# Third attention: the softmax weights are turned by DMA instead of by TensorE

**Profiler page.** How to read it: one execution, slowest core, us unless ns; L and a number is a source line. 1 busy time by engine, 2 the same in 40 slices (tenths; PEclk the granted TensorE clock), 3 DMA queues, 4 the chain that set the end, 5 groups by cost and what they waited for, 6 DMA issues and landing times.

```text
span 596.9 us, 9974 instructions; the slowest of 8 cores (587.9 to 596.9 us)
## 1 busy us (share of the span) xinstructions
PE 467.0 (78%) x3753; PEld 335.5 (56%) x3753; DVE 393.7 (66%) x813; ACT 293.7 (49%) x605; POOL 243.8 (41%) x272
## 2 busy tenths in 40 slices
PE   2499489998858828378888887759798989957996
PEld 1254277885543312236665665436565958946985
DVE  2446358676678997379999996487942336325776
ACT  1346233644430130179999997727655246313441
POOL 2000254642320350036767666287866220023682
PEclk9999869999878966659999999779999999996999
DMA  8891000002910000880000000000034021000000
GB/s 226 166 350 52 1 0 1 2 1 94 357 45 2 0 0 0 296 347 2 2 3 1 2 4 2 0 0 1 1 117 184 0 90 70 1 0 1 1 2 18
DMA packets 7127, 36.47 MB, mean 61 GB/s; under 512 B 2245, under 2 KB 3317, under 8 KB 5032
## 3 DMA queue, kind: packets, MB, share of 16 engines
q1 hardware_dynamic: 7080, 35.84, 18.1%
HBM read 35.58 MB, written 0.26 MB: 60 GB/s over the span
## 4 chain that ended last, share of the span: by engine, by line
PE 45%; DVE 26%; issue 11%; ACT 8%; POOL 5%; DMA 3%; SPq 1%; DVEq 0%; POOLq 0%
PE ps L363 10%; DVE arena_a L1418 4%; DMA arena_c<-in_a_bv 3%; ACT arena_a L1470 3%; PE ps L1269 3%; PE ps L1197 2%; PE ps L2131 2%; PE ps L2086 2%; PE ps L1519 2%; PE ps L2124 2%; DVE xn L168 2%; PE ps L629 2%; ACT arena_c L1383 2%; PE ps L1066 1%; PE ps L1510 1%
## 5 line engine op out<-in xcount | busy, mean ns | idle before, releaser
L1418 DVE TENSOR_SCALAR_CACHE_REDUCE arena_a<-ps,arena_c 128x1024 bf16<-128x1024 f32 x64 | 83.8, 1310 | 6.3 <-PE ps L1510 2.6
L1470 ACT ACTIVATE arena_a<-ps,arena_c 128x1024 f32<-128x1024 f32 x64 | 76.5, 1195 | 3.4 <-DVE arena_a L1418 3.4
L363 PE MATMUL ps<-arena_c_r 128*128 128x256 f32 (+1 forms) x378 | 70.5, 330 | 0.9 <-DVE arena_c_r L536 0.9
L149 POOL TENSOR_SCALAR var_e<-bn_mv 128x2 f32<-128x2 f32 x8 | 1.5, 193 | 160.4 <-DVE bn_mv L161 160.4
L363 PEld LDWEIGHTS ps<-arena_c_r 128*128 128x128 f32 x378 | 55.7, 208 | 6.2 <-DVE arena_c_r L536 1.1
L1519 PE MATMUL ps<-ident_hf,arena_a 128*128 128x128 f16 x512 | 40.5, 224 | 18.8 <-ACT arena_c L1383 11.2
L1519 PEld LDWEIGHTS ps<-ident_hf,arena_a 128*128 128x128 f16 x512 | 30.8, 100 | 36.9 <-POOL arena_a L1369 28.3
L1510 PE MATMUL ps<-arena_c 128*128 128x512 bf16 x128 | 40.9, 406 | 2.1 <-ACT arena_c L1459 1.1
L1369 POOL TENSOR_SCALAR arena_a<-arena_a,arena_c 128x1024 f32<-128x1024 f32 x32 | 35.9, 1122 | 3.1
L1369 POOL TENSOR_SCALAR arena_a<-arena_a 128x1024 f32<-128x1024 f32 x32 | 33.5, 1047 | 2.5
L1531 PEld LDWEIGHTS ps<-arena_c 128*128 128x128 f16 x512 | 28.7, 96 | 4.6 <-issue 1.3
(11 more groups left out here) (325 smaller groups left out, 1157.0 us busy)
## 6 DMA issues: line engine op xcount, KB each, us to landing
arena_a<-in_m_wa SPq DMA_DIRECT2D x1, 2176.0 KB, 8.5
arena_a<-in_m_wb SPq DMA_DIRECT2D x1, 2176.0 KB, 13.3
arena_b<-in_m_w SPq DMA_DIRECT2D x1, 2176.0 KB, 8.5
ctxT<-in_ctxT SPq DMA_DIRECT2D x1, 2048.0 KB, 11.1
arena_a<-in_m_wa SPq DMA_DIRECT2D x1, 2048.0 KB, 24.9
arena_a<-in_m_wb SPq DMA_DIRECT2D x1, 2048.0 KB, 30.8
arena_a<-in_m_w SPq DMA_DIRECT2D x1, 2048.0 KB, 34.2
arena_a<-in_ctx SPq DMA_DIRECT2D x1, 2048.0 KB, 10.2
```

What stands on the lines that cost most here:

```text
L363: m = nc.tensor.matmul(to, a, b, start=start and n == 0, stop=stop and n == 2, **kw)
L1418: nc.vector.tensor_scalar(scaled, score(i, half), nsq[:, j, h:h + 1], start, ALU.mult, ALU.min, accum_out=bias[:, i % 2, half:half + 1]).t ...
L1470: nc.scalar.activation(part(n, half, ex), score(n, half), ACT.Exp, scale=sq[:, j, h:h + 1], bias=bias[:, n % 2, half:half + 1], accum_out= ...
```

**Starting point.**

| | value |
|---|---|
| time, median of 3 runs | 603.46 us (595.25 to 607.78) |
| the profiled execution's own time | 598.79 us |
| its span on the slowest core | 596.9 us |
| busy over the span: PE / DVE / ACT / POOL | 78% / 66% / 49% / 41% |
| busy from 258 to 368 us, the 32 units: PE / DVE / ACT / POOL | 91.31 / 103.16 / 100.88 / 73.35 us of 110 |
| granted TensorE clock from 310 to 365 us | 1.00 |
| DMA share from 310 to 365 us | 0.01 |

**Reference program.**

```python
def _fq_unsigned(x, axis):
    s = jnp.max(x, axis=axis, keepdims=True) / 255.0
    s = jnp.maximum(s, 1e-08)
    q = jnp.clip(jnp.round(x / s), 0.0, 255.0) * s
    return x + jax.lax.stop_gradient(q - x)
# per head, over the 2048 context positions:
#   p = softmax(q @ k.T * scale);  out = _fq_unsigned(p, -1) @ v
```

**Patch.** The rounded weights leave GpSimd as f16 (1024 + level) in a buffer of their own, `n16`, three units deep. SyncE issues two transposing DMAs per unit, 128x1024 f16 each, from `n16` to `nT`, now also three units deep. The transposes on TensorE and the two copies from PSUM are gone. TensorE takes the product of unit i - 4 at step i (`LAG` = 4); before it was i - 2, with scores made one unit ahead. The space for `n16` and the third `nT` is the end of arena B; the output weights of layer 3's attention (`a3_wo`, 2048 KB), which stood there, are loaded after part 5 and waited for at their use.

```diff
-            nT = take([2, CTILES, P], F16)
+            LAG, DEPTH = 4, 3
+            far = carve(B, A3_LATE_AT, B_WORDS)
+            n16 = far([DEPTH, CT], F16)
+            nT = [take([CTILES, P], F16), take([CTILES, P], F16), far([CTILES, P], F16)]
...
                 for half, level in enumerate((first[:, j, h:h + 1], LEVELS)):
                     eng.wait_ge(em, HALVES * n + half + 1)
-                    x = part(n, half, ex)
-                    nc.gpsimd.tensor_scalar(x, x, level, MAGIC_LOW, ALU.mult, ALU.add).then_inc(nm[half], 1)
-
-            def turned(n, half):
+                    after(eng, a2_turned[n % DEPTH], 32 * (n // DEPTH))
+                    nc.gpsimd.tensor_scalar(n16[:, n % DEPTH, half * HALF:(half + 1) * HALF], part(n, half, ex), level, float(BASE), ALU.mult, ALU.add
+                                            ).then_inc(nm[half], 1)
+
+            def sync(sp):
+
                 c = CTILES // 2
-                return nT[:, n % 2, half * c:(half + 1) * c, :].rearrange("p c q -> p (c q)").bitcast(F32)
-
-            def copied_first(eng, n):
-                eng.wait_ge(tt, HALVES * n + 1)
-                after(eng, pv, n - 1)
-                nc.vector.tensor_copy(turned(n, 0), ps[:, NT, :]).then_inc(ta[0], 1)
-
-            def copied_second(eng, n):
-                eng.wait_ge(tt, HALVES * n + 2)
-                after(eng, pv, n - 1)
-                nc.scalar.activation(turned(n, 1), ps[:, NT, :], ACT.Copy).then_inc(ta[1], 1)
+                for n in range(N):
+                    after(sp, pv, n - DEPTH + 1)
+                    for half in range(HALVES):
+                        sp.wait_ge(nm[half], n + 1)
+                        nc.sync.dma_start_transpose(nT[n % DEPTH][:, half * c:(half + 1) * c, :], n16[:, n % DEPTH, half * HALF:(half + 1) * HALF]
+                                                    ).then_inc(a2_turned[n % DEPTH], 16)
+
+            sync_after[4] = sync
...
-                    if half == 0:
-                        after(eng, tt, HALVES * (n - EXS + 1))
-                    else:
+                    after(eng, nm[half], n - EXS + 1)
+                    if half:
...
-                for i in range(N + 1):
-                    if i < N:
-                        exps(i, 0)
-                        exps(i, 1)
-                    if i:
-                        copied_second(eng, i - 1)
-
-                eng.wait_ge(pv, N)
-                scratch = nT[:, 0, :, :].rearrange("p c q -> p (c q)")
+                for i in range(N):
+                    exps(i, 0)
+                    exps(i, 1)
+
+                eng.wait_ge(pv, N - 1)
+                scratch = nT[(N - 2) % DEPTH].rearrange("p c q -> p (c q)")
...
-                    for copies in ta:
-                        eng.wait_ge(copies, n + 1)
+                    eng.wait_ge(a2_turned[n % DEPTH], 32 * (n // DEPTH + 1))
...
-                for i in range(-1, N + 2):
-                    if 0 <= i - 1 < N:
-                        turn(i - 1, 0)
-                    if i + 1 < N:
-                        scores(i + 1, 0)
-                    if 0 <= i - 2:
-                        product(i - 2)
-                    if 0 <= i - 1 < N:
-                        turn(i - 1, 1)
-                    if i + 1 < N:
-                        scores(i + 1, 1)
+                for i in range(N + LAG):
+                    if i < N:
+                        scores(i, 0)
+                    if 0 <= i - LAG:
+                        product(i - LAG)
+                    if i < N:
+                        scores(i, 1)
...
-        a3_in = load(4, sem("a3_weights"), (a3_wk, d["a3_wk"]), (a3_wv, d["a3_wv"]), (a3_wq, d["a3_wq"]), (a3_wo, d["a3_wo"]))
+        a3_in = load(4, sem("a3_weights"), (a3_wk, d["a3_wk"]), (a3_wv, d["a3_wv"]), (a3_wq, d["a3_wq"]))
+        a3_out_in = load(5, sem("a3_out_weights"), (a3_wo, d["a3_wo"]), order=0)
...
                 def result(t):
+                    eng.wait_ge(*a3_out_in)
...
                 if layers_done > done:
+                    if layers_done == 5:
+
+                        sync_after[4](sp)
                     done = int(layers_done)
```

More of the change, by code:

```diff
@@ L1322, in values_turned_scalar @@
                                  ).then_inc(vt_cp, 1)
+        a2_turned = [sem(f"a2_turned_{place}") for place in range(3)]
+        sync_after = {}
+        A3_LATE_AT = 6144
         def l2_attention():
@@ L1335, in l2_attention @@
             BASE = 1024
-            MAGIC_LOW = MAGIC + 0x6400
             EXS = 3
@@ L1339, in l2_attention @@
             ex = hi([EXS, CT])
-            low = ex.rearrange("p a t -> p (a t)").bitcast(F16).rearrange("p (a t b) -> p a t b", a=EXS, b=2)[:, :, :, 0]
             scaled = hi([HALF], BF16)
@@ L1346, in l2_attention @@
             nm = sem("a2_rounded_first"), sem("a2_rounded_second")
-            tt, pv, om = sem("a2_n_turned"), sem("a2_products"), sem("a2_out")
-            ta = sem("a2_n_copied_first"), sem("a2_n_copied_second")
+            pv, om = sem("a2_products"), sem("a2_out")
             on, atr, acp, pr = sem("a2_out_scaled"), sem("a2_out_turned"), sem("a2_out_copied"), sem("a2_result")
-            NT, PVB = 6, 7
+            PVB = 7
             QU = UNITS
@@ L1406, in vector @@
                     nc.vector.tensor_copy(to, src).then_inc(qcp, 1)
[L1407 to L1410, removed]
+                for i in range(N + LAG + 1):
+                    done = i - LAG - 1
+                    if done >= 0 and done % T == T - 1:
+                        h = done // T
+                        eng.wait_ge(pv, done + 1)
                         nc.vector.tensor_copy(ao[:, :, h * E2:(h + 1) * E2], ps[:, PVB, 0:T * E2].rearrange("p (j e) -> p j e", e=E2)
@@ L1419, in vector @@
                                                     accum_out=bias[:, i % 2, half:half + 1]).then_inc(bm, 1)
-                    if 0 <= i - 1 < N:
-                        copied_first(eng, i - 1)
                 eng.wait_ge(nm[0], N)
@@ L1512, in scores @@
                     m.then_inc(sm, 1)
[L1514 to L1520, removed]
                 def product(n):
@@ L1530, in product @@
                         v = a2_vi[:, c, h * E2:(h + 1) * E2]
-                        nc.tensor.matmul(ps[:, PVB, c0:c0 + E2], nT[:, n % 2, c, :], v, start=c == 0, stop=False)
+                        nc.tensor.matmul(ps[:, PVB, c0:c0 + E2], nT[n % DEPTH][:, c, :], v, start=c == 0, stop=False)
                         m = nc.tensor.matmul(ps[:, PVB, c0:c0 + E2], less, v, start=False, stop=c == CTILES - 1)
                     m.then_inc(pv, 1)
-                for i in range(-1, N + 2):
-                    if 0 <= i - 1 < N:
-                        turn(i - 1, 0)
-                    if i + 1 < N:
-                        scores(i + 1, 0)
-                    if 0 <= i - 2:
-                        product(i - 2)
-                    if 0 <= i - 1 < N:
-                        turn(i - 1, 1)
-                    if i + 1 < N:
-                        scores(i + 1, 1)
+                for i in range(N + LAG):
[5 more added lines that the diff above has]
+                        scores(i, 1)
                 eng.wait_ge(on, 1)
@@ L1797, in build @@
         a3_wk, a3_wv, a3_wq, a3_wo = W3([KB, G3 * P]), W3([KB, G3 * P]), W3([KB, H3 * P]), W3([H3, D])
-        a3_in = load(4, sem("a3_weights"), (a3_wk, d["a3_wk"]), (a3_wv, d["a3_wv"]), (a3_wq, d["a3_wq"]), (a3_wo, d["a3_wo"]))
+        a3_in = load(4, sem("a3_weights"), (a3_wk, d["a3_wk"]), (a3_wv, d["a3_wv"]), (a3_wq, d["a3_wq"]))
+        a3_out_in = load(5, sem("a3_out_weights"), (a3_wo, d["a3_wo"]), order=0)
+        assert W3.at[0] - H3 * D == A3_LATE_AT
         K3 = carve(C, 0, C_WORDS)
```

**Predicted.** VectorE was taken to bound the 32 units, ScalarE close behind. Units at about 2.8 us instead of 3.43 save 20 us; 20 - 3 - 3 = 14 us of gain gives 589 us, range 579 to 635.

**Effect.** Faster: a run takes 0.86% less time than it did.

The changed kernel takes 594.5 us (median of 42 runs, 586.91 to 622.4), the kernel before 598.75 us (median of 42, 593.48 to 635.9). The ratio is 0.9914, 95% interval 0.9889 to 0.9940: 0.9% faster, about 5 us. Executions fall into two states, the slower with a lower clock on some cores; ratios compare the faster state only, medians are over all, and the profiled execution (597.87 us, span 596.1 us, cores from 582.1 to 596.1 us) is of the slower, so its total is not compared. The times inside the 32 units hardly differ from core to core, and those are.

What follows compares the result with a forecast made beforehand.

Steps and rivals of the forecast that it cites:

- VectorE is the bound: In the 32 units: VectorE sets the pace, ScalarE close behind; both copies are on the path, the transposes are not.
- The pace of a unit: In the 32 units: 3.43 us falls to about 2.8 us without the copies, if nothing else binds, saving 20 us.
- 3 us for waits on transfers and for the first units: Taken off the gain: waits on transfers, and first units behind the weight loads in the same queue, cost 3 us.
- 3 us for the last unit's way: After the units: from rounding through a DMA to the product takes about 3 us longer than through TensorE and copies.
- The output weights, loaded late, cost nothing: After the units: the output weights, loaded later, have about 100 us until use, so the load costs nothing.
- The strongest way to the other side: Transposing DMAs run serially at 2.8 us or worse: 69 us more, about 672 us; slower by over 2% had 0.32.
- bound of 1.4 us per half: In SyncE's DMA queue: each half's transposing DMA may take 1.4 us if the pace is to hold, little to spare.

**Why the prediction was right in its direction and too large in its size.**

The kernel was forecast at 589 us from 603.46, 14 us or 2.4% faster, and took 594.5 us from 598.75, 0.9% or about 5 us. That lies within the range of 579 to 635, but a change within 2% had been given the least chance, 0.23, and over 2% faster the most, 0.45. That the time missed by only 5.5 us is partly luck: the kernel before was measured 4.7 us lower on 42 runs than on the three that the forecast started from, while the gain was put 9 us too large.

**The main cause, outright.** The change took both PSUM copies off VectorE and ScalarE, and the 32 units fell from 108.2 to 97.0 us. They could have fallen to 90.95 us, which they took with the products in two PSUM banks and transposing DMAs for the first three units only (the later products then read old weights). In the changed kernel these 6.1 us go almost wholly to one wait: in 13 of the 32 units VectorE gets the second half's scores late, because on TensorE they stand behind a product that waits for a PSUM bank. This wait is dear only because TensorE's clock fell to its lower level in most of the stage: it costs 0.54 us each time at a granted clock of 0.50, and 0.07 us where the clock was 1.00. Outside the units, the way from the last minimum to the output's scaling grew by 2.0 us, which leaves 9.1 us. The mean core keeps 8.2 of them (591.8 us in 15 executions before, 583.6 in 27 after), and 1.2 more are lost because the slowest core, whose time counts, now stands 6.2 us over the mean instead of 5.0.

**VectorE is the bound: right.** The prediction said that the copies of 0.685 and 0.583 us are on the path and the transposes on TensorE are not. With the copies gone and the new waits removed, a unit takes 2.89 us instead of 3.43, and VectorE waits for scores only once, 1.4 us at the start. With 16 idle transposes per unit put back on TensorE, and no copies, the units took 98.25 us, 1.2 us more than 97.03, not the 108.2 of before.

**The pace of a unit: this step failed.** The prediction put 2 x (1.31 + 0.083) = 2.79, about 2.8 us, and 20 us of gain. Measured were 97.0 / 31.5 = 3.08 us and 11.1 us of gain. The difference of 0.29 us per unit is 9.1 us and falls into these parts:

- 3.1 us: VectorE's own pace is 2.89 and not 2.79 us per unit, even where no engine keeps it waiting. Between two minima lie about 50 ns more than the two instructions' durations, which their sum leaves out: 340.68 - 339.21 = 1.47 us where the minimum takes 1.34 and the read 0.08. The small copy of a finished head is not a part of it, since it fits into the distance that is there anyway.
- 6.1 us: the wait for the PSUM bank at the lower clock, for which the sum had no term. A head's first product waits until VectorE has copied the last head out of the same bank, and the second half's scores stand behind that product in TensorE's queue. Such a unit took 3.43 us instead of 2.89 at a clock of 0.50, and 2.96 at 1.00. With the full clock in all 13 places the wait would cost 13 x 0.07 = 0.9 us, an estimate from these distances.

The prediction's 3 us for waits on transfers and for the first units did not show in the changed kernel: with the DMAs of all but three units taken away and the single bank kept, the units took 96.8 us, as good as 97.0. There is such a wait, but the bank's wait covers it. With products in two banks the units took 93.6 us, 3.4 less, and the products then waited for late DMAs; with these taken away as well, 90.95 us, another 2.65 less. The first minimum starts at 251.5 us, before at 252.3, so the start behind the weight loads cost nothing.

The bank's wait could have been read from the diff. Before, the scores were made one unit ahead of the minima; the new loop makes them in the same step, with the product in between. The semaphore was the same in both kernels, only the distance changed. Its price could not, as it hangs on the clock. That putting the lead back would remove the wait is argued from the code; the run that removed it used a second bank.

**3 us for the last unit's way: right in kind, 2.0 us measured.** Last minimum to scaling is 10.7 us, before 8.8; with the last units' DMAs gone it is 6.5 us.

**The output weights, loaded late, cost nothing: borne out as far as the runs go.** With that alone moved, the ratio was 1.005 (0.9992 to 1.0108), and the part after the units 216.2 us against 215.3, so a small loss is not excluded. The weights landed 7.4 us after their issue at 374.0 us and were first used at 508.7 us.

**The strongest way to the other side, transposes one after the other at 2.8 us: did not come.** A half holds the queue for 1.31 us, so a unit's two need 2.63 us, under the 2.89 us of VectorE; the 3.4 us to landing overlap with the next issue. The prediction's bound of 1.4 us per half was met with 0.1 us to spare, which no row could tell beforehand.

**What the prediction did not have: TensorE's clock.** It called the transposes off the path and did not ask what their going would do to the clock. The clock fell from 1.00 to 0.57 in the second half of the units, and the scores' mean matmul rose from 406 to 583 ns. The Trainium skill, "TensorE: Matmul & The Clock Gate", section "What's actually happening", says that a hardware block sets the share of clock pulses by how busy TensorE has been recently; the runs agree, since 16 idle transposes per unit bring it to 1.00 beside the same DMAs and it stays at 0.61 to 0.65 with the DMAs of all but three units taken away. The low clock alone costs the units nothing: once the waits were gone they took 90.95 us at 0.68 to 0.76. It costs through the bank's wait, about 5.2 of the 6.1 us by the estimate above. The idle transposes could not win this back, since eight of them stand between the product and the scores that VectorE waits for: with them the distance there is 1.93 us at 1.00, against 1.97 at 0.50 without.

**What stays open.** After the units, the profiled execution of the changed kernel took 220.4 us instead of 215.3 on the mean of the cores. Windows of two of its cores (busy us and count of PE, PEld, DVE, ACT, POOL; then granted clock, DMA share, GB/s), both from 100 to 140 us after the last addition to x_res; the slower core first (222.9 us), then the other (216.6 us):

```profile
473.20:493.20 20.00, 17.85 (x127) 13.80 (x125) 9.29 (x21) 12.21 (x44) 1.83 (x2) 0.75 0.32 119
493.20:513.20 20.00, 20.00 (x136) 18.35 (x136) 8.02 (x17) 7.79 (x29) 0.00 (x0) 0.74 0.00 1
```

```profile
468.30:488.30 20.00, 17.12 (x164) 12.88 (x162) 9.24 (x22) 12.27 (x45) 1.83 (x2) 1.00 0.31 119
488.30:508.30 20.00, 19.95 (x159) 18.12 (x158) 8.95 (x19) 8.69 (x30) 0.00 (x0) 1.00 0.01 2
```

The same code ran at 0.75 on one core and at 1.00 on the other. In steps of 2 us the 0.75 is one stretch of 20 us at 0.50 on the slower core, from 483.2 to 503.2 us. Just before it TensorE was busy 2.03 of 4 us, from 479.2 on; the other core had the same lull, busy 2.04 of 4 us from 474.3 on, and stayed at 1.00. The time is that of the slowest core, so such a stretch on any of eight takes from the gain. Why one core gets it is not settled: with a full clock in the units, by idle transposes ahead of the scores and two banks, two cores still took 222.3 and 223.0 us. In the runs of the experiments this part was 215.9 to 218.0 us on the mean of the cores, each from one execution. Open too is why the core times above leave 7 us (8.2 less 1.2), where the ratio says 5; the 15 executions of the kernel before were taken beside the experiments and not beside the 27.

**What to carry to other kernels.**

When an operation leaves the bounding engine, look for what its schedule hid: write down, for each wait, how many units lie between its two ends before and after, and which instructions stand behind the waiting one in the same queue. Here a semaphore that had cost nothing took 6.1 us, because scores queued behind a product; with a second buffer for the small result the wait is nearly gone, and 3.4 us come back, until the next wait shows. Price such a wait at the clock that the changed kernel will have: taking work off TensorE halved its clock for most of the stage, and the same wait was 0.07 us at one level and 0.54 at the other. A sum of instruction durations is a lower bound of a pace: take the distance from start to start where the engine does not wait, and where waits overlap take both away together, since one alone shows only the outer one.

**What the runs showed of the hardware that was not expected.**

- SyncE's queue issues transposing DMAs of 256 KB from SBUF to SBUF every 1.31 us, landing after 3.4 us (3.1 at least, 5.9 at most), beside all other engines at work; the DMA engines' share is then 1.01 to 1.09 in the windows of the units of the changed kernel, over the eight cores.
- TensorE with 42.29 us of modelled busy time in 50 us was granted 0.57 of its clock; with 38.78 us in 45, the 16 transposes per unit among it, 1.00. The same busy share, 0.85 and 0.86, stood beside both levels.
- With 16-column matmuls the product hardly slows at the lower level: its 32 matmuls took 344.48 - 343.61 = 0.87 us at 0.50 on the changed kernel's slowest core, and 332.25 - 331.44 = 0.81 us at 0.99. The scores' 512-column matmuls take 631 ns in the median there, and 379 in the kernel before.
